# The last two pairs of a graph attention kernel, interleaved, with the last layer norms on three engines

**Profiler page.** One profiled execution on the slowest core, in us unless ns is written; L12 is line 12 of the kernel. 1 busy time (PEld: TensorE's weight loads), 2 busy tenths in 40 slices (PEclk: granted clock), 3 DMA queues, 4 the chain that ended last, 5 costly groups with the idle time before them and its releaser, 6 DMA issues.

```text
span 849.4 us, 19904 instructions
## 1 busy us (share of the span) xinstructions
PE 834.7 (98%) x5800; PEld 808.0 (95%) x5800; DVE 718.6 (85%) x1805; ACT 631.1 (74%) x1647; POOL 639.4 (75%) x696
## 2 busy tenths in 40 slices
PE   9999999999999999999999999999999999999994
PEld 6899999999999999999999999999999999999993
DVE  5988888888888888888888888888888888888874
ACT  6557777877777777877777877777777777777767
POOL 2968787787788788778778778778778778778431
PEclk9999999999999999999999999999999999999997
DMA  8034343444343344343344343344344344443223
GB/s 300 12 111 162 113 155 120 129 131 160 111 161 129 112 136 154 115 157 130 111 136 154 126 146 130 117 134 151 132 139 134 123 128 146 139 133 131 91 78 125
DMA packets 54729, 112.52 MB, mean 132 GB/s; under 512 B 4272, under 2 KB 12464, under 8 KB 54704
## 3 DMA queue, kind: packets, MB, share of 16 engines
q1 hardware_dynamic: 54416, 111.69, 40.0%
q10 hardware_dynamic: 288, 0.52, 0.2%
HBM read 78.64 MB, written 33.55 MB: 132 GB/s over the span
## 4 chain that ended last, share of the span: by engine, by line
PE 93%; DVE 4%; ACT 1%; issue 1%; POOL 0%; POOLq 0%; DVEq 0%; ACTq 0%
PE banks L283 81%; PE banks L501 10%; PE banks L508 1%; DVE xo_lo L875 1%; DVE wy_lo L875 1%; PE banks L506 1%; DVE m_lo L875 1%; DVE yt L878 0%; ACT squares L678 0%; DVE v_lo L875 0%; DVE mt L1075 0%; ACT expd L657 0%; ACT p_hi L667 0%; DVE x_in L1011 0%; DVE wr_lo L875 0%
## 5 line engine op out<-in xcount | busy, mean ns | idle before, releaser
L283 PE MATMUL banks<-xo_hi,m_hi 128*128 128x256 f32 (+1 forms) x884 | 250.0, 283 | 1.1 <-DVE xo_lo L875 0.8
L283 PE MATMUL banks<-xo_hi,m_lo 128*128 128x256 f32 (+1 forms) x884 | 250.3, 283 | 0.0
L283 PE MATMUL banks<-xo_lo,m_hi 128*128 128x256 f32 (+1 forms) x884 | 250.1, 283 | 0.0
L283 PE MATMUL banks<-wy_hi,xo_hi 128*128 128x384 f32 (+1 forms) x528 | 177.8, 337 | 0.9 <-DVE v_lo L875 0.7
L283 PE MATMUL banks<-wy_hi,xo_lo 128*128 128x384 f32 (+1 forms) x528 | 177.7, 336 | 0.0
L283 PE MATMUL banks<-wy_lo,xo_hi 128*128 128x384 f32 (+1 forms) x528 | 176.7, 335 | 0.0
L1211 POOL TENSOR_TENSOR xo_lo<-raw,xo_hi 128x768 fp32r<-128x768 f32 x120 | 168.9, 1407 | 2.1 <-ACT xo_hi L579 1.3
L283 PEld LDWEIGHTS banks<-xo_hi,m_hi 128*128 128x128 f32 x884 | 166.7, 189 | 2.9 <-DVE xo_lo L875 1.1
L283 PEld LDWEIGHTS banks<-xo_hi,m_lo 128*128 128x128 f32 x884 | 166.3, 188 | 0.6
L283 PEld LDWEIGHTS banks<-xo_lo,m_hi 128*128 128x128 f32 x884 | 166.1, 188 | 0.7
L878 DVE TENSOR_TENSOR vt<-banks,vt 128x256 f32<-128x256 f32 x310 | 129.4, 417 | 34.5 <-PE banks L283 30.7
(11 more groups left out here) (121 smaller groups left out, 1898.3 us busy)
## 6 DMA issues: line engine op xcount, KB each, us to landing
x_in<-in_x SPq DMA_DIRECT2D x64, 512.0 KB, 4.1
out_y<-x_in SPq DMA_DIRECT2D x63, 512.0 KB, 3.0
raw<-in_xt SPq DMA_DIRECT2D x62, 512.0 KB, 3.4
adj_in<-in_adjt SPq DMA_DIRECT2D x64, 128.0 KB, 2.3
wqt_raw<-in_wqt SPq DMA_DIRECT2D x4, 256.0 KB, 5.2
w_raw<-in_w SPq DMA_DIRECT2D x2, 512.0 KB, 7.5
wkt_raw<-in_wkt ACTq DMA_DIRECT2D x2, 256.0 KB, 4.3
wkt_raw<-in_wkt SPq DMA_DIRECT2D x2, 256.0 KB, 6.7
```

What stands on the lines that cost most here:

```text
L283: last = nc.tensor.matmul(to, lt[:, c, :], rt[:, c, :], start=opens and c == n == 0, stop=c == 1 and n == 2, skip_group_check=not opens)
```

**Timings so far.**

| what | value |
|---|---|
| time, median of 3 runs (lowest to highest) | 851.57 us (851.23 to 851.83) |
| profiled execution: its time, its span | 851.14 us, 849.4 us |
| busy: PE, DVE, ACT, POOL | 98%, 85%, 74%, 75% |
| granted TensorE clock over the span | 0.993 |
| chain that ended last, by engine | PE 93%, DVE 4%, ACT 1%, issue 1% |
| PE busy in 830 to 835, 835 to 840, 840 to 845 us | 5.00, 0.79, 2.46 us |

**Reference program.**

```python
# x (128, 128, 512) f32, adj (128, 128, 128) int, weight, wq, wk (512, 512) f32
output = jnp.einsum('bni,io->bno', x, weight)
q = jnp.einsum('bni,io->bno', x, wq)
k = jnp.einsum('bni,io->bno', x, wk)
alpha = jnp.einsum('bno,bmo->bnm', q, k)
alpha = jnp.maximum(alpha, 0.0) * (adj != 0)
alpha = softmax(alpha, axis=1)
return layernorm(x + jnp.einsum('bnm,bmo->bno', alpha, output), axis=-1)
```

**Modification.** Up to the second pair of the last round TensorE's work is as before. Then `last_pairs` takes the V products of pair 62 (the last but one) and the products of pair 63 (the last) in turn. Pair 63's alpha comes first, and its V is made of eight whole block products, in the banks that Y used; the weight block that this needs is loaded again and split. The softmax of pair 63 has tiles of its own. ScalarE, VectorE and GpSimd follow orders of their own in this stretch. In the last norms GpSimd scales both batches of pair 61 and the first of pair 63, ScalarE scales pair 62, and VectorE centres, squares and scales the second batch of pair 63. The core of the diff (semaphores and blank lines left out):

```diff
+        last_n = slice(P, 2 * P)
+        last_w = raw[0][:, 0:2, :]
+        last_p_hi, last_p_lo = xo_hi0[:, A11, :, 0:P], xo_lo0[:, A11, :, 0:P]
+        last_a21 = xo_hi0[:, A11, :, last_n], xo_lo0[:, A11, :, last_n]
+        last_b12 = xo_hi0[:, S2, :, :], xo_lo0[:, S2, :, :]
+        last_kept = raw[1][:, 4, :].rearrange("p (a b) -> p a b", a=2)
+        last_expd = raw[1][:, 5, :].rearrange("p (a b) -> p a b", a=2)
+        last_attended = v_a, v_b
...
-            for k in range(4):
-                half(rounds - 1, k)
-            half(rounds, 0)
+            half(rounds - 1, 0)
+            sp.dma_start(last_w, w[:, 0:2, HALF:d]).then_inc(last_w_loaded, 16)
+            for k in range(1, 3):
+                half(rounds - 1, k)
+            for i in range(2):
+                sp.wait_ge(last_normalised[i], 1)
+                sp.dma_start(out_q[pairs - 3 + i, :, :, :], x_in[1 + i][:, :, :]).then_inc(stored[1 + i], 16)
+            sp.wait_ge(last_normalised[2], 1)
+            sp.dma_start(out_q[pairs - 1, :, 0, :], x_in[3][:, 0, :]).then_inc(stored[3], 16)
...
+            def last_product(left, right, to, opens=False):
+                return product(to, left, right, opens).then_inc(last_v_done, 1)
+            def last_pairs():
+                r, k = rounds - 1, 2
+                n, group = pairs - 2 - FIRST, rounds * 2 - 2
+                def x_of(place):
+                    return xo_hi[1][:, place, :, last_n], xo_lo[1][:, place, :, last_n]
+                def w_of(place, c0, c1):
+                    return wy_hi[:, place, :, c0:c1], wy_lo[:, place, :, c0:c1]
+                b22 = wr_hi[:, S4 - S2, :, :], wr_lo[:, S4 - S2, :, :]
+                pe.wait_ge(y_c11_lo, n + 2)
+                pe.wait_ge(v_c11_lo, n)
+                v_product(A11, 0, 1, v_a, opens=True)
+                pe.wait_ge(v_c21, n)
+                pe.wait_ge(alpha_added, n)
+                v_product(S2, 0, 1, v_b, opens=True)
+                pe.wait_ge(y_lo_done, group * 3 + 2)
+                last_product(x_of(A11), w_of(A11, P, BANK), y_a[:, 0:HALF + P], opens=True)
+                pe.wait_ge(v_c12, n)
+                pe.wait_ge(y_dc21_lo, group + 1)
+                v_product(S1, 0, 1, v_c, opens=True)
+                pe.wait_ge(v_u2, n + 1)
+                v_product(S3, 0, 1, v_b)
+                pe.wait_ge(v_s1, n + 1)
+                pe.wait_ge(y_lo_done, group * 3 + 3)
+                v_product(A12, 0, 1, v_a)
+                last_product(x_of(A12), w_of(A12, P, BANK), y_a[:, 0:HALF + P])
+                last_product(x_of(S1), w_of(S1, 3 * P, BANK), y_a[:, HALF + P:BANK])
+                last_product(x_of(A22), w_of(A22, 3 * P, BANK), y_a[:, HALF + P:BANK])
+                attend(r, 1)
+                pe.wait_ge(v_u3, n + 1)
+                v_product(A22, 0, 1, v_b)
+                pe.wait_ge(v_c22, n + 1)
+                v_product(S4, 0, 1, v_c)
+                pe.wait_ge(y_c21, n + 2)
+                pe.wait_ge(last_w_lo, 1)
+                last_product(x_of(A11), last_b12, y_b[:, 0:HALF], opens=True)
+                last_product(x_of(A12), b22, y_b[:, 0:HALF])
+                pe.wait_ge(last_x_lo, 1)
+                last_product(last_a21, w_of(A11, P, P + HALF), y_b[:, HALF:BANK])
+                last_product(x_of(A22), w_of(A12, P, P + HALF), y_b[:, HALF:BANK])
+                pe.wait_ge(y_c12, n + 2)
+                last_product(last_a21, last_b12, y_c[:, 0:HALF], opens=True)
+                last_product(x_of(A22), b22, y_c[:, 0:HALF])
+                attend(r, 2)
+                pe.wait_ge(last_p_lo_done, 1)
+                pe.wait_ge(last_c11_lo, 1)
+                pe.wait_ge(masked_done, pairs - 1)
+                pe.wait_ge(v_c21, n + 1)
+                for b in range(2):
+                    pe.wait_ge(last_v_lo, b + 1)
+                    cols = slice(b * d, (b + 1) * d)
+                    terms = [(last_p_hi, v_hi[1]), (last_p_hi, v_lo[1]), (last_p_lo, v_hi[1])]
+                    for t, (p, v) in enumerate(terms):
+                        last = nc.tensor.matmul(last_attended[b], p[:, b, :], v[:, cols], start=t == 0, stop=t == 2)
+                    last.then_inc(attn_done, 1)
...
-            for k in range(4):
+            for k in range(2):
                 half(rounds - 1, k)
-            attend(rounds, -1)
+            last_pairs()
...
+            r, n = rounds - 1, pairs - 1 - FIRST
+            half(r, 0)
+            v_rest(r, 0)
+            v_s1_copy(r, 1)
+            y_s1_copy(r, 3)
+            exponent(r, 0)
+            copy_alpha(r, 1)
+            p_high(r, 0)
+            y_hi_first_slot(r, 2)
+            square(r, -1)
+            v_c11(r, 1)
+            y_c11(r, 3)
+            normalise(r, -1)
+            act.wait_ge(v_done, (n - 2) * EACH + NTH[A11])
+            nc.scalar.copy(last_a21[0], raw[1][:, 0, :].rearrange("p (c n) -> p c n", c=2)).then_inc(last_x_hi, 1)
+            y_hi_second_slot(r, 2)
+            square(r, 0)
+            y_hi_d_c21(r, 3)
+            v_rest(r, 1)
+            v_s1_copy(r, 2)
+            act.wait_ge(last_w_loaded, 16)
+            act.wait_ge(v_done, (n - 2) * EACH + NTH[S2])
+            nc.scalar.copy(last_b12[0], last_w).then_inc(last_w_hi, 1)
+            y_hi_c12(r, 3)
+            exponent(r, 1)
+            copy_alpha(r, 2)
+            p_high(r, 1)
+            v_c11(r, 2)
+            normalise(r, 0)
+            act.wait_ge(last_max, 1)
             for b in range(2):
+                last = nc.scalar.activation(last_expd[:, b, :], last_kept[:, b, :], ACT.Exp, bias=last_neg_max[:, b:b + 1],
+                                            accum_out=last_row_sum[:, b:b + 1])
+            last.then_inc(last_exp, 1)
+            act.wait_ge(attn_done, pairs * 2 - 4)
+            nc.scalar.copy(v_hi[1][:, 0:HALF], y_a[:, 0:HALF]).then_inc(last_c11_hi, 1)
+            act.wait_ge(last_inv, 1)
+            for b in range(2):
+                last = nc.scalar.activation(last_p_hi[:, b, :], last_expd[:, b, :], ACT.Identity, scale=last_row_inv[:, b:b + 1])
+            last.then_inc(last_p_hi_done, 1)
+            act.wait_ge(residual_done, pairs * 2 - 4)
+            act.wait_ge(offset_done, pairs - 4)
+            nc.scalar.activation(neg_mean[1][:, :], x_sum[1][:, :], ACT.Copy, scale=-1.0 / d).then_inc(mean_done, 1)
+            act.wait_ge(mean_done, pairs - 2)
+            nc.scalar.activation(squares[:, 0, :], x_in[1][:, 0, :], ACT.Square, bias=neg_mean[1][:, 0:1],
+                                 accum_out=square_sum[1][:, 0:1])
+            exponent(r, 2)
+            v_rest(r, 2)
+            p_high(r, 2)
+            nc.scalar.activation(squares[:, 1, :], x_in[1][:, 1, :], ACT.Square, bias=neg_mean[1][:, 1:2],
+                                 accum_out=square_sum[1][:, 1:2]).then_inc(squared, 1)
+            act.wait_ge(last_v_done, 8)
+            nc.scalar.copy(v_hi[1][:, HALF:3 * HALF], y_b).then_inc(last_v_hi, 1)
+            act.wait_ge(last_v_done, 10)
+            nc.scalar.copy(v_hi[1][:, 3 * HALF:2 * d], y_c[:, 0:HALF]).then_inc(last_v_hi, 1)
+            for i, (t, b) in enumerate([(0, 0), (0, 1), (1, 0)]):
                 one = slice(b, b + 1)
-                act.wait_ge(residual_done, pairs * 2 - 1 + b)
-                act.wait_ge(offset_done, pairs - 2)
-                nc.scalar.activation(neg_mean[1][:, one], x_sum[1][:, one], ACT.Copy, scale=-1.0 / d).then_inc(mean_done, 1)
-                act.wait_ge(mean_done, pairs + b)
-                nc.scalar.activation(squares[:, b, :], x_in[3][:, b, :], ACT.Square, bias=neg_mean[1][:, one],
-                                     accum_out=square_sum[1][:, one]).then_inc(squared, 1)
+                act.wait_ge(residual_done, pairs * 2 - 3 + i)
+                act.wait_ge(offset_done, pairs - 3 + t)
+                nc.scalar.activation(neg_mean[t][:, one], x_sum[t][:, one], ACT.Copy, scale=-1.0 / d).then_inc(last_mean, 1)
+                act.wait_ge(last_mean, i + 1)
+                nc.scalar.activation(squares[:, 0, :], x_in[2 + t][:, b, :], ACT.Square, bias=neg_mean[t][:, one],
+                                     accum_out=square_sum[t][:, one]).then_inc(last_squared, 1)
+            act.wait_ge(offset_done, pairs - 1)
             for b in range(2):
-                one = slice(b, b + 1)
-                act.wait_ge(offset_done, pairs + b)
-                nc.scalar.activation(x_in[3][:, b, :], x_in[3][:, b, :], ACT.Identity, bias=offset[1][:, one],
-                                     scale=rstd[1][:, one]).then_inc(normalised, 1)
+                last = nc.scalar.activation(x_in[2][:, b, :], x_in[2][:, b, :], ACT.Identity, bias=offset[0][:, b:b + 1],
+                                            scale=rstd[0][:, b:b + 1])
+            last.then_inc(last_normalised[1], 1)
+            act.wait_ge(last_normalised[3], 1)
+            act.dma_start(out_q[pairs - 1, :, 1, :], x_in[3][:, 1, :]).then_inc(stored[3], 16)
...
```

(137 more changed lines are left out.)

**Estimate beforehand.** TensorE sets the pace to its last V product, then the other engines: last matmul 842.5 - 5.5 + 1.0 + 0.5 = 838.5 at the latest; 839.4 + 2.0 + 0.7 + 1.8 + 2.9 = 846.8 against 849.4, so 849.0 us, range 847.0 to 851.2.

**Outcome.** Run time stayed within half a per cent, up by 0.18%.

The changed kernel takes 852.87 us (median of 20 runs, 852.04 to 853.37) where the kernel before takes 851.49 us (20 runs): ratio 1.0018, 95% interval 1.0012 to 1.0024. It is 1.4 us slower, outside the predicted range of 847.0 to 851.2 us. The profiled execution has a span of 851.3 us against 849.4.

The account below looks back on a forecast made before the run.

Parts of the forecast that it names:

- the forecast end of the span, 846.8 us: End of the last store: last residual at 839.4, then 2.0, 0.7, 1.8 and 2.9 us, against 849.4 before.
- the way to slower: VectorE and ScalarE lag, TensorE stalls before both weighted sums at half clock, GpSimd's scales delay powers: 852.8 us; slower 0.08.
- The last pair's idle time and low clock can be won, 5.5 us at the most.: Before and in the last weighted sum: at most 4.2 us of TensorE idle time plus 1.3 us of low clock.
- The stall of 0.5 us: TensorE waits about 0.5 us before pair 62's weighted sum for ScalarE and VectorE, none before the last.
- Whole blocks cost 1.0 us: Last pair's V products: 2560 columns in place of 2304 cost 0.7 us, unhidden weight loads of 128-column matmuls 0.3 us.
- The last residual ends 1.4 us behind the last matmul.: VectorE's tail: V to split and four residuals of 0.69 us, the last ending at about 839.4 us.
- The norm takes 4.5 us and the last store 2.9.: After the last residual: VectorE's norm work 2.0, power 0.7, GpSimd's scale 1.8; store 2.6 plus 0.3 us behind others.

**Why the prediction was wrong.**

**The main cause.** The changed kernel is slower because three new tiles of 8 bytes per partition, allocated in the middle of the list, moved everything behind them by 96 bytes against the operands ahead of them, and TensorE runs the unchanged main loop slower so: 51.10 us a round of four pairs in place of 50.77. Over the kernel that is about 5 us. With the same three tiles allocated last, and no instruction added, taken out or moved, the kernel took 847.9 us where the kernel before took 851.3. With three unused tiles in that place the kernel before took 856.6 us. The change of order itself is worth 3.4 us (851.3 - 847.9), the placement takes 5.0 us (852.9 - 847.9), and so 1.4 us net was lost.

**The step that failed** is a term that the prediction put at nothing. It set the forecast end of the span, 846.8 us, against 849.4 and took all that lies ahead of the last two pairs as unchanged, without giving a reason; its code is the same. The weighted sum of pair 60, ahead of any changed TensorE work, came 5.57 us late (819.79 against 814.22). Neither the range nor the way to slower (stalls and half clock at the end) had room for a loss outside the changed stretch. For the changed stretch alone the forecast of a gain held: 847.9 us lies in its range. Several of the terms behind it were off all the same.

**"The last pair's idle time and low clock can be won, 5.5 us at the most."** That they can be won is right, the limit is not. With the tiles put back TensorE has no idle time from pair 60's weighted sum to its last matmul, and the granted clock stays at 1.00. For this stretch it took 22.75 us (813.75 to 836.50) where the kernel before took 28.24 (814.22 to 842.46). That is 5.5 us less after the extra products were paid for, some 1.3 us as worked out below, so some 6.8 us were won. Two things were left out of the limit. The products also covered small waits that the kernel before had between 820 and 825 us (busy 4.68 of 5.00 us, and some blocks of six matmuls that took longer than elsewhere). And six matmuls of a weighted sum take 1.39 us at full clock in the steady loop, not the 1.66 us of the one sum that the prediction took, so the low clock had cost 1.5 us and not 1.3. The stall of 0.5 us that I expected before pair 62's weighted sum did not come. The last matmul came 6.0 us sooner (836.50 against 842.46; 0.5 of this lies ahead of the stretch), where 4.0 to 4.5 had been forecast. That the net gain of this stretch equals the limit of 5.5 us is chance.

**"Whole blocks cost 1.0 us"** (0.7 us for the columns, 0.3 for weight loads). The columns were right, the narrow matmuls cost more. This is the timeline of the changed kernel, the 128-column matmuls of the last alpha:

```profile
830.97 0.28 PE L317 MATMUL banks<-wy_lo,xo_hi 128*128 128x128 f32 x1
831.08 0.27 PE L317 MATMUL banks<-wy_hi,xo_lo 128*128 128x128 f32 x1
831.20 0.27 PE L317 MATMUL banks<-wy_hi,xo_hi 128*128 128x128 f32 x1
831.31 0.28 PE L317 MATMUL banks<-wy_lo,xo_hi 128*128 128x128 f32 x1
```

They start 0.11 us apart, as the 256-column ones do (0.12). Twelve at half the columns could have come 0.06 us apart, so some 0.6 us are lost where I had put 0.3, and the whole is some 1.3 us.

**"The last residual ends 1.4 us behind the last matmul."** It was 0.7 us (837.23 against 836.50), as before: VectorE had the splits and pair 62's residuals done in time and waited for the last matmuls. These are the chain's last pieces in the run with the tiles put back:

```profile
835.92 0.64 DVE x_in L1406
836.57 0.59 issue
837.15 0.09 DVE x_in L1406
...
838.11 1.11 POOL rstd L1492
...
839.45 0.69 POOL rstd L1591
...
840.18 1.12 POOLq L47
```

**"The norm takes 4.5 us and the last store 2.9."** From the last residual to GpSimd's scaled batch it took 4.1 us (837.23 to 841.31). GpSimd's power for pair 62 stands ahead of the last one in the chain and took 1.11 us, which I had left out, but the rest was shorter: its 128x512 scale took 1.06 us where I put 1.4 to 2.2. The stores took 4.0 us (841.31 to 845.3) where the kernel before took 2.6. The windows of that run show what they did:

```profile
840.00:845.30 5.30, 0.00 (x0) 0.00 (x0) 0.49 (x1) 1.05 (x2) 1.20 (x2) 0.56 0.53 198
```

At 198 GB/s over 5.3 us, 1.05 MB left the core: pair 62's two batches and both of pair 63. VectorE, ScalarE and GpSimd finish their norms almost together (at 840.7, 841.0 and 841.3 us); up to 841.3 us no data moved, and then all three stores did, at up to 387 GB/s (842.5 to 843.5 us). The tail after the last residual is thus 8.1 us against 6.2 before, 1.9 us given back, where the prediction had 7.4. Together: 5.5 won up to the last matmul less 1.9 is 3.6 us, the 3.4 us that the times show. The forecast gain of 2.6 us was low by 0.8, and its time, 849.0 us, lies 1.1 us above what the change gives when the tiles don't move.

**How the placement acts** is shown only in part. With every tile 96 bytes up the time is unchanged (851.31 us against 851.36), so for this shift it is how the tiles lie to one another and not an address. With only the tiles behind `xo_lo1` moved the kernel is 0.7 us slower, and with `xo_hi1` and `xo_lo1` moved as well 5.3 us. So most of the loss needs these two, which with `xo_hi0` and `xo_lo0` are read by 84 of the 90 matmuls of a pair. With 64 bytes the loss is 3.7 us, so it isn't the place within 64 bytes.

The starts of the single matmuls say more than their durations, whose ends are modelled. They were taken over eleven rounds, from the fourteenth weighted sum on. Every round of a kernel takes the same time to 1 ns: 50.766 to 50.767 us before, 51.099 to 51.100 us after. Meanwhile single instructions of VectorE, ScalarE and GpSimd start at places in the round that differ by up to 105 ns from round to round in the kernel before, and by up to 129 ns in the changed one. The 0.33 us of a round are not spread evenly: from one matmul's start to the next it is between 10 ns less and 12 ns more than before. And where only the tiles behind `xo_lo1` were moved, 71 of the 90 matmuls of a pair follow each other as before to 0.3 ns. All of the extra, 12 to 15 ns a pair, lies at the six matmuls of the weighted sum, which read moved tiles (`v_hi`, `v_lo`, `p_hi`, `p_lo`), at the twelve behind them and at the one ahead. The other engines work on moved tiles in the rest of the pair too. Both speak for TensorE's own reads of one tile after another, and against a collision with another engine. But that is argued: no run takes the other engines away or tells TensorE's moving operand from its weight loads, and why a distance matters at all stays open.

The operations of VectorE, ScalarE and GpSimd in the loop take the same time to about 3%, some longer and some shorter (the sum into `vt` 417 ns before and after, ScalarE's split of V 835 and 834). The page SBUF — State Buffer of the Trainium skill says, under "two separate sides", that TensorE never waits for another engine there, and the page TensorE: Matmul & The Clock Gate, under "Step-by-step: what each phase is for", that loading the next weights takes no read bandwidth from the running matmul. The first agrees with the equal rounds. By the two together I would expect the placement to change nothing. The runs disagree: with equal instructions, 96 bytes between the tiles changed the kernel's time by 0.6%.

**What to carry to other kernels.**

Where TensorE is busy all the time, compare the steady loop of both traces before explaining a change at the end: find the same weighted sum in both and see by how much it has already moved. Allocate new small tiles behind the large operands, so that a change in one stage doesn't shift the operands of another; and when a result can't be explained by the code, pad the kernel before to the same layout and time that. Engines that share the last norms finish together, and then their stores are under way at once: from the last scaled batch to the end it took 4.0 us in place of 2.6. Giving the last store less to wait behind is the next thing to try; no run here does.

**What was not expected of the hardware.**

- How tiles lie to one another in SBUF changes the pace of back-to-back matmuls: 50.77 us a round as before, 50.99 with `xo_hi1` and all behind it 64 bytes up, 51.10 with them 96 bytes up, 50.82 with only the tiles behind `xo_lo1` 96 bytes up, 50.77 again with all tiles 96 bytes up. The rounds of one layout are equal to 1 ns.
- Matmuls of 128 columns with new weights each start 0.11 us apart, no closer than those of 256 (0.12 us).
- GpSimd's power on 128x2 took 1.11 us the one time that it ran beside VectorE's squares, and 0.69 us right after. That the squares are the reason is not shown.
